# Attention scores of a graph network: features moved to the partitions, the sum over features moved to TensorE

## The diff under test

W1 and b1 are scaled beforehand by the absolute value of W2, and its signs are kept as a column. PE forms the sums of P and Q with features on partitions and edges along the free axis (operands swapped). ScalarE writes the positive part as 16 bits, VectorE what is left of it as 16 bits more. PE sums over features: each 128 x 128 block of either part is loaded as weights and multiplied by the column of signs, one column of output, sixteen such products for a step with a batch and a unit. One pair of sigmoids on ScalarE and one subtraction on VectorE serve batch and unit together, a step later. The weighted sums come one step later than before, and four buffers get one more copy.

```diff
-            def scores(n, p, q):
...
-                for i in range(m):
-                    z = nc.vector.scalar_tensor_tensor(
-                        out=spare[i][:, :], in0=bank[q % 2][:, i * P:(i + 1) * P], scalar=0.0, in1=vec[:, W2, :],
-                        op0=ALU.max, op1=ALU.mult, accum_out=zs[q % 2][:, i:i + 1])
...
+            def batch_rest(b):
+                dve.wait_ge(batch_high, b + 1)
+                nc.vector.scalar_tensor_tensor(
+                    out=relu_low[BATCH][b % 2][:, :], in0=bank[b % 2][:, :], scalar=0.0, in1=relu_high[BATCH][b % 2][:, :],
+                    op0=ALU.max, op1=ALU.subtract).then_inc(batch_low, 1)
...
+            def pair_rest(u):
+                dve.wait_ge(pair_high, u + 1)
+                nc.vector.scalar_tensor_tensor(
+                    out=relu_low[UNIT_OF_SLOTS][u % 2][:, :], in0=bank[5][:, :], scalar=0.0,
+                    in1=relu_high[UNIT_OF_SLOTS][u % 2][:, :], op0=ALU.max, op1=ALU.subtract).then_inc(pair_low, 1)
...
+            def attend(s, b, after, first):
                 u = s - LEAD
+                if s and (batch_at[s - 1] is not None or unit_at(s - 1) is not None):
+                    split_weights(s - 1)
+                    if batch_at[s - 1] is not None:
+                        spread_weights(s - 1, batch_at[s - 1])
+                    if unit_at(s - 1) is not None:
+                        weigh_pair(s - 1, u - 1)
                 if b is not None:
+                    batch_rest(b)
+                if 0 <= u < TOTAL:
+                    pair_rest(u)
+                if 0 <= u + 2 < TOTAL:
+                    turn_pair(u + 2)
+                if 0 <= u < TOTAL:
+                    mark_pair(u)
...
+            def add_features(s):
...
+                if b is not None:
+                    pe.wait_ge(batch_low, b + 1)
+                if u is not None:
+                    pe.wait_ge(pair_low, u + 1)
...
+                    for i in range(TPB):
+                        to = bank[6][:, kind * TPB + i:kind * TPB + i + 1]
+                        nc.tensor.matmul(to, relu_high[kind][k % 2][:, i * P:(i + 1) * P], signs[:, :],
+                                         start=True, stop=False)
+                        z = nc.tensor.matmul(to, relu_low[kind][k % 2][:, i * P:(i + 1) * P], signs[:, :],
+                                             start=False, stop=True)
+                z.then_inc(z_psum, 1)
...
                 if u:
-                    pe.wait_ge(pair_z_ready, u)
-                for i in range(4):
...
+                    pe.wait_ge(pair_low, u)
+                for a in range(2):
+                    h = source_block(u, a)
+                    for half in range(2):
+                        nc.tensor.matmul(bank[5][:, a * 2 * P:(a + 1) * 2 * P], p_table[:, h, half * D:(half + 1) * D],
+                                         turned_hot[u % 3][:, a * 2 * P:(a + 1) * 2 * P], start=a + half == 0, stop=False)
...
                 if b is not None:
                     scored(b // BPS, b // BPS % 2, b % BPS)
-                    if b >= 2:
-                        sums((b - 2) // BPS, (b - 2) // BPS % 2, (b - 2) % BPS)
                 if 0 <= u < TOTAL:
                     fetch_pair(u)
-                if 0 <= u - 2 < TOTAL:
-                    sum_pair(u - 2)
+                if s:
+                    add_features(s - 1)
+                if 0 <= u - 3 < TOTAL:
...
+                    sum_pair(u - 3)
...
+                if b is not None and b >= 3:
+                    sums((b - 3) // BPS, (b - 3) // BPS % 2, (b - 3) % BPS, blocks_folded(s - 1))
...
-            def pair_sigmoids(u):
-                act.wait_ge(pair_z_ready, u + 1)
-                for i in range(4):
-                    z = nc.scalar.activation(unused[i][:, :], terms[u % 2][:, i, :], ACT.Identity,
-                                             accum_out=pair_z[u % 2][:, i:i + 1])
...
             for s, b in enumerate(batch_at):
                 u = s - LEAD
...
                 if b is not None:
-                    sigmoids(b // BPS, b // BPS % 2, b % BPS)
+                    batch_relu(b)
+                if 0 <= u < TOTAL:
+                    pair_relu(u)
+                    copy_rows(u)
+                if s and (batch_at[s - 1] is not None or unit_at(s - 1) is not None):
+                    sigmoids(s - 1)
```

More of the change, by code:

```diff
@@ L36, in gnn_kernel @@
     X_MAX, X_MIN = 16.0, 1.0 / 16
+    W2_MAX = 64.0
     GROUP = 4
@@ L63, in gnn_kernel @@
     TOTAL = UNITS * DENSE
-    STEPS = TOTAL + LEAD + 2
-    assert BUCKETS % 2 == 0 and UNITS >= 13 and BATCHES_POOLED <= STEPS and UNITS * 8 <= P
+    STEPS = TOTAL + LEAD + 3
+    assert BUCKETS % 2 == 0 and UNITS >= 13 and BATCHES_POOLED <= STEPS - 3 and UNITS * 8 <= P
     assert TPS == 2 * GT and NB * TW + TW <= 2048 and NB * KW <= AWAY and BATCHES % BPS == 2
@@ L69, in gnn_kernel, with unit_at, scored_steps, batches_until @@
     for b in range(BATCHES_POOLED):
-        batch_at[b * STEPS // BATCHES_POOLED] = b
+        batch_at[b * (STEPS - 3) // BATCHES_POOLED] = b
+    def unit_at(s):
+        return s - LEAD if 0 <= s - LEAD < TOTAL else None
+    def scored_steps(s):
+        return sum(batch_at[k] is not None or unit_at(k) is not None for k in range(s + 1))
+    def batches_until(s):
+        return sum(b is not None for b in batch_at[0:max(s + 1, 0)])
+    def units_until(s):
+        return min(max(s + 1 - LEAD, 0), TOTAL)
+    FOLD_STEP = UNITS + 4 + LEAD
+    def batches_summed(s):
+        return max(batches_until(s) - 3, 0) if s < STEPS else BATCHES_POOLED
+    def blocks_folded(s):
+        return sum(due(k, FOLD_STEP, UNITS, DENSE - 1) is not None for k in range(s + 1))
+    def columns_at(s):
+        return 0 if batch_at[s] is not None else TPB, TPB if unit_at(s) is None else 2 * TPB
     def due(at, first, every, end):
@@ L145, in gnn_kernel @@
         reused = taken[0]
-        turned_hot = [carve(region, taken, [8 * P], f16) for _ in range(2)]
+        turned_hot = [carve(region, taken, [8 * P], f16) for _ in range(3)]
         slots_here = [carve(region, taken, [8 * P], f16) for _ in range(3)]
         hot = [carve(region, taken, [2, HD, 2], f16) for _ in range(2)]
-        hot_weights = [carve(region, taken, [4, HD, 2], f16) for _ in range(2)]
+        hot_weights = [carve(region, taken, [4, HD, 2], f16) for _ in range(3)]
         hot_end = taken[0]
-        y_rows = [carve(region, taken, [2, 4 * D], f16) for _ in range(3)]
+        y_rows = [carve(region, taken, [2, 4 * D], f16) for _ in range(4)]
         att = carve(region, taken, [DENSE, D])
-        terms = [carve(region, taken, [4, D]) for _ in range(2)]
+        relu_high = [None, [carve(region, taken, [TPB * P], f16) for _ in range(2)]]
+        relu_low = [[carve(region, taken, [TPB * P], f16) for _ in range(2)] for _ in range(2)]
+        BATCH, UNIT_OF_SLOTS = range(2)
         q_pair = [carve(region, taken, [2, D], f16) for _ in range(2)]
-        pair_z = [carve(region, taken, [4]) for _ in range(2)]
-        pair_w = [carve(region, taken, [4]) for _ in range(2)]
-        pair_split = [carve(region, taken, [2, 2, 2], f16) for _ in range(2)]
+        weights = [carve(region, taken, [2 * TPB]) for _ in range(2)]
+        weight_parts = [carve(region, taken, [TPB, 2, 2], f16) for _ in range(2)]
         listed = [carve(region, taken, [TPS], i32) for _ in range(LISTS)]
@@ L198, in gnn_kernel @@
         basebc = sb("basebc", [P, NBAT], f32)
-        base = {k: sb(f"base{k}", [1, NBAT + 4], i32) for k in (0, 2)}
+        base = {k: sb(f"base{k}", [1, NBAT + 4], i32) for k in (0, 4)}
         rowid = sb("rowid", [P, SB], f32)
@@ L216, in gnn_kernel @@
         b2s = sb("b2s", [P, 1], f32)
+        w2_column = sb("w2_column", [P, 2], f32)
+        signs = sb("signs", [P, 1], f16)
         stage_words = (GT * MW + 2 * GT * P + 2 * NB * KW) // 2
@@ L298, in gnn_kernel @@
         Qs = [PQ[i][:, D:2 * D] for i in range(2)]
+        relu_high[BATCH] = [PQ[i][:, :].bitcast(f16) for i in range(2)]
         q16 = [sb(f"q16{i}", [P, 2, D], f16) for i in range(2)]
@@ L306, in gnn_kernel @@
         ws = [sb(f"ws{i}", [P, TPB], f32) for i in range(2)]
-        wsplit = [sb(f"wsplit{i}", [P, TPB, 2], f16) for i in range(2)]
-        ohW = [sb(f"ohW{i}", [P, TPB, 2, JW], f16) for i in range(2)]
+        ohW = [sb(f"ohW{i}", [P, TPB // 2, 2, 2, JW], f16) for i in range(3)]
         fbn = [[sb(f"fbn{r}{i}", [P, GROUP, 6], f32) for i in range(2)] for r in range(2)]
@@ L383, in gnn_kernel @@
         s_psum = sem("s_psum")
-        z_ready = sem("z_ready")
+        batch_high = sem("batch_high")
+        batch_low = sem("batch_low")
+        z_psum = sem("z_psum")
         w_ready = sem("w_ready")
@@ L1312, in hop2 @@
                     dve.wait_ge(y_ready, norm + 1)
-            dve.wait_ge(w_loaded, 16 * 7)
+            dve.wait_ge(w_loaded, 16 * 8)
+            link = chained(dve, "prep", 11, 4)
```

(158 more changed lines are left out.)

98 lines of the change are left out of this document (27 added, 71 removed).

## What the kernel has to compute

```python
edge_feat = jnp.concatenate([x[src], x[tgt]], axis=1)
h = jax.nn.relu(edge_feat @ W1 + b1)
w = jax.nn.sigmoid(h @ W2 + b2)[:, 0]
agg = jax.ops.segment_sum(w[:, None] * x[src], tgt, num_segments=x.shape[0])
attended = x + agg
```

## Where the time went without the edit

| | before |
|---|---|
| median of 3 runs (lowest, highest) | 1413.72 us (1412.87, 1416.35) |
| the profiled execution: its time, its span | 1410.61 us, 1408.9 us |
| busy: PE, VectorE (DVE), ScalarE (ACT), GpSimd (POOL) | 1004.7, 981.1, 674.2, 656.7 us |
| 760 to 960 us: PE, DVE, ACT, POOL busy | 145.46, 120.70, 120.52, 114.91 us of 200 |
| 960 to 1160 us: PE, DVE, ACT, POOL busy | 143.00, 121.24, 119.34, 117.89 us of 200 |
| granted TensorE clock in those two stretches | 0.75, 0.79 |

### Profiler output for the unedited kernel

The page is one execution under the profiler, slowest core; times in us unless marked ns, Lnnn a source line. Parts: engine busy times, 40 slices in busy tenths (PEclk is TensorE's granted clock), DMA queues, the critical chain, the costliest instruction groups (busy, mean ns, idle before and its releaser), DMA issues.

```text
span 1408.9 us, 32758 instructions
## 1 busy us (share of the span) xinstructions
PE 1004.7 (71%) x9885; PEld 775.3 (55%) x9886; DVE 981.1 (70%) x3477; ACT 674.2 (48%) x2508; POOL 656.7 (47%) x789
## 2 busy tenths in 40 slices
PE   4766666898998999237776767676777757777760
PEld 3666655677787877125444545454545545554550
DVE  7988887899998886126666666566656656566666
ACT  6555555311000222025655666565656556565666
POOL 1000001366753675765555565555555555555502
PEclk9999999899999999558888778668877788877795
DMA  3000000000000111435454455445455454445401
GB/s 82 1 0 0 0 0 1 1 3 3 2 2 2 40 42 47 141 115 149 132 150 143 140 153 147 124 142 151 144 146 143 141 147 135 141 132 151 141 28 47
DMA packets 77263, 120.07 MB, mean 85 GB/s; under 512 B 20488, under 2 KB 39484, under 8 KB 77116
## 3 DMA queue, kind: packets, MB, share of 16 engines
q0 software_dynamic: 22272, 60.85, 15.5%
q1 hardware_dynamic: 54844, 57.44, 13.5%
HBM read 111.41 MB, written 6.81 MB: 84 GB/s over the span
## 4 chain that ended last, share of the span: by engine, by line
DVE 37%; PE 27%; another core or an unknown queue 14%; issue 13%; ACT 6%; DVEq 1%; POOL 1%; ACTq 0%; POOLq 0%
PE bank L1748 6%; DVE t L1346 5%; DVE stage L997 4%; DVE region L1412 4%; PE bank L1633 4%; DVE region L1396 3%; PE bank L1835 3%; DVE region L1428 2%; PE bank L1848 2%; PE bank L1635 2%; ACT PQ L2104 2%; PE bank L1787 2%; PE bank L1709 2%; DVE stage L1160 2%
## 5 line engine op out<-in xcount | busy, mean ns | idle before, releaser
L891 POOL DMA_INDIRECT region<-src_split,region x464 | 445.9, 961 | 321.4 <-issue 112.6
L1346 DVE SCALAR_TENSOR_TENSOR t<-bank,vec 128x128 f32<-128x128 f32 x464 | 107.0, 287 | 198.1 <-remote 171.4
L1748 PE MATMUL bank<-U,region 128*128 128x256 f16 (+1 forms) x1875 | 235.2, 275 | 3.8 <-DVE U L1137 2.1
L1826 PE MATMUL bank<-xs,region 128*128 128x128 f16 x572 | 127.9, 247 | 127.5 <-DVE region L1412 74.0
L2104 ACT ACTIVATE PQ<-region 128x128 f32<-128x128 f32 x572 | 169.7, 300 | 65.7 <-issue 37.8
L1748 PEld LDWEIGHTS bank<-U,region 128*128 128x128 fp8e4 x1875 | 178.8, 98 | 35.8 <-DVE U L1137 2.8
L2093 ACT CAST region<-bank 128x512 f16<-128x512 f32 x286 | 153.5, 580 | 86.8 <-remote 47.4
L1988 ACT CAST region<-bank 128x500 f32 x202 | 119.9, 594 | 92.1 <-PE bank L1635 68.2
L1848 PE MATMUL bank<-region 128*128 128x256 f16 x572 | 123.1, 343 | 32.7 <-issue 26.0
L1828 PE MATMUL bank<-region 128*128 128x128 f16 x572 | 132.2, 253 | 14.2 <-issue 14.2
L1826 PEld LDWEIGHTS bank<-xs,region 128*128 128x128 f16 x572 | 63.3, 111 | 143.5 <-issue 143.3
(11 more groups left out here) (272 smaller groups left out, 2349.7 us busy)
## 6 DMA issues: line engine op xcount, KB each, us to landing
region<-slot_rows SPq DMA_DIRECT2D x143, 256.0 KB
region<-src_split,region POOLq DMA_INDIRECT x464
region<-in_dst_dram SPq DMA_DIRECT2D x116, 64.0 KB
region<-tgt_split SPq DMA_DIRECT2D x116, 16.0 KB
src_split<-U SPq DMA_DIRECT2D x25, 64.0 KB, 1.5
src_split<-xs SPq DMA_DIRECT2D x25, 64.0 KB, 1.5
tgt_split<-q SPq DMA_DIRECT2D x25, 64.0 KB, 1.6
slot_rows<-aggT SPq DMA_DIRECT2D x88, 3.2 KB
```

The lines of the kernel that those rows point to most:

```text
L891: nc.gpsimd.indirect_dma_start(out=G[:, p * TPS + i, :], out_offset=None, in_=src_split, in_offset=bass.IndirectOffsetOnAxis(ap=listed[n % ...
L1346: z = nc.vector.scalar_tensor_tensor(out=spare[i][:, :], in0=bank[q % 2][:, i * P:(i + 1) * P], scalar=0.0, in1=vec[:, W2, :], op0=ALU.max ...
L1748: z = nc.tensor.matmul(bank[2 * (k % 2) + p][:, 0:width], count[:, h, b * P:(b + 1) * P], U[k % 2][:, h, 0:width], start=h == 0, stop=h == ...
L1826: nc.tensor.matmul(to, here, p_table[:, h, 0:D], start=True, stop=False)
```

## Forecast, written ahead of the run

It took a ring between engines in the attention loop as the bound, 6.5 us per batch step before and 5.7 after; counting 0.22 us on each of 146 steps, 32 us, it predicted 1382 us, range 1325 to 1445.

## Timing with the edit

Change in run time: +25.6%.

The changed kernel takes 1779.48 us (median of 10 runs, 1773.7 to 1782.74) against 1416.39 us before: a ratio of 1.2561, 95% interval 1.2533 to 1.259, or 363 us more.

A forecast was written before the change was run, and what follows sets the result against it.

The forecast's parts named there:

- a ring of unit products, ScalarE and VectorE: Attention loop after the change: unit products 0.67, ScalarE 2.32, VectorE 2.27 us, with four hand-overs of 0.12: 5.7 us.
- PE's other products move beside it: Attention loop: PE's products outside the 5.7 us ring were taken to overlap it, adding nothing to the step.
- 32 us as won: Whole attention loop: 0.22 us gained on each of 146 steps; a batch step falls some 0.8 us on paper.
- the sum for the kernel before: Attention loop before the change, step with a batch: PE and VectorE work in turn, 3.34 + 3.16 = 6.5 us.
- Sixteen were put at 0.6 us: PE's sixteen added one-column products: about 0.6 us, judged from twelve 20-column ones that took 0.46 us.
- ScalarE's row copies: Two row copies counted inside the ring, in ScalarE's 2.32 us with the positive part and two sigmoids.
- The sentence on the other side: Longer ring through three engines collects every hand-over and PE's mid-group stalls: steps 5.5 us, time 1452 us; chance of slower 0.34.

## Afterwards

### Why the prediction was wrong

**The main cause: a wait that came to span the step.** The forecast summed a ring of unit products, ScalarE and VectorE to 5.7 us a step, let the rest of PE's work overlap it ("PE's other products move beside it") and counted 32 us as won (0.22 us a step, where its sum gave a step with a batch 0.8; no row stands behind that discount). The kernel became 363 us slower. PE's closing sums of a batch (its weighted sums of y) wait until VectorE has added the sums of the batch before. In the changed kernel VectorE makes that addition at the end of its step, the step begins with a wait for ScalarE's sigmoids, and these wait for PE's one-column products of the same step. So PE idled 3.1 us a batch ahead of the closing sums (281.6 us in 900), VectorE idled 509.8 us ahead of its split, and the gathers, their buffers held, 459.9 us; a step took 7.89 us instead of 5.23. With the addition alone moved to the head of VectorE's step the kernel took 1572.3 us instead of 1779.5: 207 of the 363 us. With it in the middle of the step it took 1661.1 us, so the time follows the place. The step of the prediction that failed is this overlap: the ring was summed over the scores and left out PE's wait for the addition, though the change moved the closing sums by one batch and the addition by two.

Nor was the sum for the kernel before, 6.5 us against 6.59 measured a batch, a support for the ring. It added recorded times of PE, and in that trace VectorE's scores begin in the median 2.8 us after the recorded end of the products that they wait for (the 64 of 85 batches between 800 and 1360 us at which VectorE stood waiting). That the sum came out was luck in part.

**The one-column products were mis-sized and misplaced.** Sixteen were put at 0.6 us, from twelve 20-column products recorded in 0.46 us, and off the ring. They stand on it: the sigmoids wait for them, and VectorE's split for the sigmoids. With a quarter of them the changed kernel took 1659.1 us, 0.077 us a product; with the addition at the head, 1460.1 instead of 1572.3 us, 0.072 each. The records lie 0.027 us apart, but the sigmoids began 1.83 us after the row products ahead of the sixteen (median 1.74). Each product loads 128 x 128 weights for one column, and the trace gives such a load 107 ns on average. The Trainium skill ("TensorE: Matmul & The Clock Gate", section "LDWEIGHTS (loading the stationary operand)") puts a load at the number of its columns over 1.2 in ns, 107 ns for 128: the trace agrees. As an estimate from that page sixteen make 1.7 us, near the 1.83 us seen. That the loads set the price is not shown: no run changed them alone, and the runs with a quarter of the products gave two thirds of 107 ns for each.

**A shared bank cost a little more.** The change put the folded block (a finished block of the units' sums) into the bank of the closing sums, so that ten times in the loop these waited for VectorE to take the block. With the addition at the head and a quarter of the one-column products, taking the block at the head of the step as well gave 1439.0 instead of 1460.1 us, 21 us. The Trainium skill ("PSUM — Partial Sum Buffer", section "PSUM bank collisions raise a hardware error") says that two engines may not use one bank in the same partitions at once, even at different columns, which would be a reason for the wait; no run here leaves it out or shows a collision.

**The parts do not add up exactly, but nearly:** 207 us for the addition, 112 for twelve of sixteen products, 21 for the block, 340 of 363. The last of these kernels stands 18 us above the kernel before, which took 1421.1 us beside it (1416.4 beside the changed kernel). Those 18 us are not explained; four of the sixteen products and ScalarE's place in the ring are still in them.

**The clock lost with the rest.** The granted clock in the loop was 0.63 to 0.66, against 0.75 and 0.79 before, with PE busy 117.64 to 124.82 us of 200 instead of 143.00 and 145.46. The levels mix step by step: four unit products of the changed kernel took 0.60 us at a granted clock of 1.00, which is 2.4 GHz (at 1196 us, PE idle 1.17 us before), and 1.01 us at 0.50, 1.2 GHz, in the next step (at 1200.7, idle 1.47 us before). With the addition at the head the clock was 0.69, with fewer products as well 0.74 and 0.75. No run held the clock and changed the rest, so its share is inside the numbers above.

**What was right.** VectorE's and ScalarE's instructions fell (3477 to 2562, 2508 to 1397) and so did their busy time (981.1 to 930.5 us, 674.2 to 578.6), and ScalarE did come into the ring. In the changed kernel the lighter load bought nothing: both engines stood idle longer. ScalarE's row copies, which the forecast put on the ring, are hidden behind the one-column products, and show only when most of these are gone: with the addition at the head and a quarter of the products, ScalarE's idle time ahead of the sigmoids fell from 98.3 us (of 700) to 11.5 (of 600). The sentence on the other side had the direction, by another mechanism: hand-overs and PE's stalls collected in a longer ring, 1452 us, where an awaited addition made it 1779. Its chance of 0.34 was too small for a change that moved the order of every engine.

### What to carry to other kernels

When a pipelined loop is restaged, draw each engine's new order and walk every wait round, those that give a buffer back too: a small instruction at the end of one engine's step, awaited by another in the same step, puts the two in series (207 us here for one 0.17 us addition). Place such a release ahead of the step's first wait. Price a chain of products with few columns by when its semaphore releases somebody, not by the spacing of its records; the weight loads, 107 ns each, gave the nearer estimate for sixteen here.

### What the runs showed of the hardware that was not expected

One-column products with weights of their own cost 0.072 to 0.077 us each where something waits for the last of them, and 0.042 us added to the old order, while their records in the trace lie 0.027 us apart: the recorded start of a later product (the closing sums at 1206.89 us, in the kernel with the addition at the head) can even lie ahead of the release of an earlier one (the sigmoids at 1207.65). Starts on PE in the trace are thus no measure of when a chain of small products ends.

It is not only products of one column. In the kernel before, eight 128-column products of a batch are recorded as over at 1104.59 + 0.62 = 1105.21 us, and VectorE's scores, which wait for them, begin at 1109.80:

```profile
1104.59 0.62 PE L1787 MATMUL bank<-region 32*128 32x128 f16 x8
...
1106.38 3.39 another core or an unknown queue
1109.78 0.02 issue
1109.80 0.94 DVE t L1346 x8
```

(The first row is from the timeline, the others are from the chain.) What held the products back is not shown.
